# Softmax bounds of a per-channel attention stage: computed from the signs of the queries on GpSimd and TensorE instead of on VectorE, with key scans out of PSUM and another table of ScalarE's own exponentials

## The chip, the cores and the metric

One core of a Trainium2 chip runs the whole program. The metric is the device time of one execution in microseconds (us), as the median of the runs. Engines: PE is TensorE, DVE is VectorE, ACT is ScalarE, POOL is GpSimd, SP is SyncE, which only issues transfers here.

## The reference

Four layers, each an attention and a feed-forward with a layer norm behind it, on 4 batches of 512 positions of width 128. The change touches only the attention of layer 3:

```python
Q = (x @ Wq + bq).reshape(b, s, H, C) * inv_sqrt_c      # H = 16 heads, C = 64 channels
K = (x @ Wk + bk).reshape(b, s, H, C)
V = (x @ Wv + bv).reshape(b, s, H, C)
scores = jnp.einsum('bshq,bshk->bshqk', Q, K)            # an outer product per position and head
scores = jnp.where(triu(ones((C, C)), 1), -inf, scores)  # channel q sees channels k <= q
w = jax.nn.softmax(scores, axis=-1)
attn = jnp.einsum('bshqk,bshk->bshq', w, V).reshape(b, s, HID)
return attn @ Wo + bo
```

Each position attends among its own 64 channels, so there are 64 x 64 / 2 products per head and position, and no large matmul.

## The kernel before, in words

Layers 0 to 2 come first, then a loop over the 4 batches holds layer 3's attention, the **channel stage** (channel_pe, channel_act, channel_pool and channel_dve, L1580, L1632, L1683, L1707), and the routing of the last feed-forward; then come the experts. In a batch the stage goes over 4 **tiles** (tt) of 128 positions, one position per partition. The 64 queries of a head lie last channel first; half 1 of them is channels 31 to 0, half 0 is channels 63 to 32.

A tile has 18 **steps** (NC = 18; EARLY = 6, LATE = 14), each a chunk of up to 1536 (key, query, head) triples per partition:

- POOL multiplies query and key (the product, L1699) into one of five buffers D3. It waits until the chunk five before has been weighed and summed.
- DVE subtracts the query's bound, an upper limit of its scores, held in psM (subtract, L1749), two steps ahead of the step in hand.
- ACT takes the exponential (L1668).
- PE sums the exponentials over keys by transposing matmuls into psD (the denominator, L1567 in sum_chunk, counted by den).
- DVE multiplies them by the values, held in psV (weigh, L1763), into one of two buffers W3.
- PE sums those into psA (the numerator, L1567, num).

The highest 8 channels of half 0, the **own** ones (OWN = 8), take another way: ACT computes exp(key x query - bound) itself, query as the scale and minus the bound, NB, as the bias: 8 x 16 = 128 small instructions per tile (own_scores, L1658) into the buffer EA. OWN_AT (L1499) deals them out to steps 1 to 14, 9 or 10 each. When all 128 are there, PE sums them in four parts (own_den, L1576: two parts at step 15, two at 16), DVE weighs them (L1769: two parts at step 16, two at 17), and PE sums them (own_num, L1576: two parts at step 17, two at step 0 of the next tile). The next tile's first own exponential waits for the last of own_num, because EA is one buffer.

The **bound** of a query q is max(q x PMX, q x PMN): PMX and PMN are the running maximum and minimum of the keys, two scans on DVE (scan_keys, L1722) over a by-head copy KH of the keys. maxima (L1725) then makes it for one half in three DVE instructions (L1735, L1736, L1737), and for half 0 makes NB as well (L1741). For the next tile, the projections of K and Q go through one bank on PE (fill_qk, L1539) at steps 8 to 11; ACT moves them out at steps 9 to 12 (move_qk: copy L1640, and for K the by-head copy L1644); DVE scans at step 12, makes the bounds of half 1 at step 14 and those of half 0 at step 0 of the next tile, for which ACT copies queries into psM at step 17 (L1672). finish (L1777, L1783) divides a half. rstd_pool, stats and scale normalise the tile before.

The order of all this is written out by hand: on each engine a loop over steps issues what the constants name, and engines meet in semaphores counted up. An engine does its own list strictly in turn.

## Time and profile before

| | us |
|---|---|
| median of 3 runs (3172.16 to 3179.82) | 3172.32 |
| the profiled execution | 3174.18 |
| its span | 3169.8 |
| channel stage of one batch, from the first scan to the last tile's own normalisation (1479.1 to 1858.2 in the first) | 379.1 |
| DVE busy in it | 354.5 |
| PE busy in it | 305.4 |
| ACT busy in it | 278.9 |
| POOL busy in it | 273.7 |

A batch's pass is 402.8 us long (the scans of the first two batches start at 1479.10 and 1881.93), so the four passes are half of the span. Times inside the trace are us from the start of the span. In a line of the timeline, the first number is the start, the second the duration of the instructions merged in it; overlapping ends make durations a little longer than the distance from start to start. What stands in brackets is idle time before it and who ended it.

### The profile page before, as it was taken

Reading aid. Unit: us, or ns where it says so; the run is one execution under the profiler, and the core shown is the slowest. Engines: PE = TensorE matmul, PEld = TensorE weight load, DVE = VectorE, ACT = ScalarE, POOL = GpSimd, SP = SyncE. Lnnn points to the kernel's source line nnn. Section 1 sums busy time; section 2 is a strip of 40 time slices with the busy share of each in tenths; the row PEclk is TensorE's granted clock in tenths of the full one; section 3 lists DMA queues with packets and bytes.
Section 4 is the critical chain, followed back from the end, with each engine's and each line's share of the span. In section 5 each row is a group of like instructions: output and inputs, shape, how many; then the busy total and the mean of one; then the engine's idle time right before and its main releaser. Section 6 shows DMA issues by size and latency. Waiting matters only on the chain. (4 is left out here: it accounts for less than half of the span.)

```text
span 3169.8 us, 52042 instructions
## 1 busy us (share of the span) xinstructions
PE 2604.1 (82%) x19172; PEld 2064.7 (65%) x19172; DVE 2241.0 (71%) x4180; ACT 1852.8 (58%) x4363; POOL 1560.7 (49%) x1473
## 2 busy tenths in 40 slices
PE   5998899889987998697888878888778887688867
PEld 2565556555655565596777767777667777677756
DVE  3358335933593359335999969999699996999964
ACT  2546454644454445323788738877398774877743
POOL 1322222232323232315887728877288762887725
PEclk9999899989998999798999989999999999899989
DMA  9100100010000000292000000000000000000005
GB/s 252 33 1 1 45 1 1 1 38 7 1 1 25 20 1 1 74 322 88 4 8 1 1 5 4 8 1 1 4 5 8 1 1 5 4 8 1 1 24 168
DMA packets 75380, 93.27 MB, mean 29 GB/s; under 512 B 9324, under 2 KB 61339, under 8 KB 74984
## 3 DMA queue, kind: packets, MB, share of 16 engines
q1 hardware_dynamic: 42836, 60.98, 6.1%
q10 hardware_dynamic: 27092, 18.49, 2.5%
q0 software_dynamic: 5184, 10.29, 1.0%
q8 instruction: 160, 2.62, 0.3%
q14 instruction: 108, 0.88, 0.1%
HBM read 61.58 MB, written 28.62 MB: 28 GB/s over the span
## 5 line engine op out<-in xcount | busy, mean ns | idle before, releaser
L1699 POOL TENSOR_TENSOR arena<-arena 128x1536 f32<-128x1536 f32 (+9 forms) x480 | 1037.4, 2189 | 290.6 <-DVE arena L1763 244.1
L1567 PE MATMUL psum<-ident,arena 128*128 128x128 f32 (+7 forms) x7168 | 874.7, 280 | 297.1 <-ACT arena L1668 288.8
L1567 PEld LDWEIGHTS psum<-ident,arena 128*128 128x128 f32 (+7 forms) x7168 | 798.1, 138 | 404.7 <-ACT arena L1668 356.2
L1658 ACT ACTIVATE arena<-arena 128x64 f32<-128x64 f32 (+7 forms) x2048 | 708.2, 485 | 121.1 <-PE psum L1576 121.1
L1763 DVE TENSOR_TENSOR arena<-arena,psum 128x1536 f32<-128x1536 f32 (+9 forms) x480 | 494.1, 1061 | 52.2 <-ACT arena L1668 44.5
L900 POOL TENSOR_SCALAR arena<-arena 128x512 f32<-128x512 f32 (+3 forms) x512 | 265.0, 537 | 504.6 <-DVE arena L863 504.4
L1668 ACT ACTIVATE arena<-arena 128x1536 f32<-128x1536 f32 (+2 forms) x288 | 407.2, 1417 | 179.5 <-DVE arena L1749 179.5
L1749 DVE TENSOR_TENSOR arena<-arena,psum 128x1536 f32<-128x1536 f32 (+9 forms) x480 | 493.1, 1061 | 14.3 <-POOL arena L1699 12.5
L821 ACT ACTIVATE arena<-arena 128x512 f32<-128x512 f32 (+3 forms) x512 | 281.7, 552 | 187.1 <-DVE arena L856 187.1
L517 POOL TENSOR_SCALAR veps<-mv 128x1 f32<-128x1 f32 x112 | 21.7, 194 | 542.7 <-DVE mv L512 538.1
L774 PEld LDWEIGHTS psum<-ident,arena 128*128 128x128 f32 x1280 | 145.5, 147 | 168.0 <-ACT arena L832 79.6
L774 PE MATMUL psum<-ident,arena 128*128 128x128 f32 x1280 | 190.7, 291 | 67.8 <-ACT arena L832 38.8
L1576 PE MATMUL psum<-ident,arena 128*128 128x128 f32 (+7 forms) x2048 | 234.0, 273 | 0.0
L1576 PEld LDWEIGHTS psum<-ident,arena 128*128 128x128 f32 (+7 forms) x2048 | 223.4, 138 | 1.2
L732 PE MATMUL psum<-arena 64*128 64x256 f32 (+3 forms) x1024 | 189.6, 476 | 10.0 <-DVE arena L856 8.1
L856 DVE CUSTOM_DVE_ANT_0 arena<-psum,cmask 128x384 f32<-128x384 f32 (+3 forms) x256 | 112.0, 488 | 119.9 <-PE psum L732 119.9
L790 PE MATMUL psum<-arena 128*64 128x128 f32 x2560 | 184.1, 286 | 0.4
L790 PEld LDWEIGHTS psum<-arena 128*64 128x64 f32 x2560 | 141.2, 140 | 30.1 <-issue 27.7
L538 ACT ACTIVATE xT<-psum 128x128 f32<-128x128 f32 x96 | 25.3, 277 | 222.7 <-PE psum L533 222.7
L856 DVE CUSTOM_DVE_ANT_0 arena<-psum,arena 128x512 f32<-128x512 f32 (+3 forms) x256 | 112.3, 488 | 60.5 <-PE psum L732 31.4
L500 PE MATMUL psum<-ident 128*128 128x128 f32 x976 | 135.7, 286 | 20.5 <-PEq L1828 17.7
L500 PEld LDWEIGHTS psum<-ident 128*128 128x128 f32 x976 | 129.7, 205 | 29.5 <-issue 21.5
(273 smaller groups left out, 3605.7 us busy)
## 6 DMA issues: line engine op xcount, KB each, us to landing
arena<-in_L_ffn_W SPq DMA_DIRECT2D x39, 768.0 KB
arena<-in_L_ffn_W SPq DMA_DIRECT2D x23, 514.0 KB
rows_d<-xrow ACTq DMA_DIRECT2D x1, 9504.0 KB, 54.2
y_d<-cmask SPq DMA_DIRECT2D x4, 2304.0 KB, 12.3
arena<-rows_d SPq DMA_DIRECT2D x62, 66.0 KB, 3.6
y_d<-arena POOLq DMA_DIRECT2D x39, 64.0 KB, 4.9
arena<-in_L_ffn_h_w ACTq DMA_DIRECT2D x2, 1024.0 KB
wa<-in_L_attn_W_attn ACTq DMA_DIRECT2D x1, 1536.0 KB
```

Of the source, the lines that this page charges most:

```text
L500: nc.tensor.matmul(psum[:, bank, 0:P], ident[:], ident[:], start=True, stop=True)
L774: last = nc.tensor.transpose(GX[:, half, c:c + P], two(PRG[b % 4])[:, half, c:c + P], ident[:])
L790: last = nc.tensor.matmul(bank[half * HD:(half + 1) * HD, j * P:(j + 1) * P], V[:, c:c + HD], pt[:, half, j * g.n + kt * P:j * g.n + (kt + ...
L821: nc.scalar.activation(pr, pr, ACT.Exp, bias=nb[:, u:u + 1], scale=-1.0, accum_out=rsum[:, u:u + 1]).then_inc(s["probs"], 1)
L900: nc.gpsimd.tensor_scalar(pr, pr, rinv[:, u:u + 1], 1.0, ALU.mult, ALU.mult).then_inc(s["scaled"], 1)
L1567: last = nc.tensor.matmul(ps[ch.half][0:rows, to:to + P], buf[:, c:c + rows], ident[:], start=first, stop=False, is_transpose=True, skip_g ...
L1576: last = nc.tensor.matmul(ps[0][0:rows, 0:P], EA[:, k * NH * OWN:k * NH * OWN + rows], ident[:], start=False, stop=k == HD - 1, is_transpo ...
L1658: nc.scalar.activation(by_key[:, 0:HD - r, j], keys[:, h, 0:HD - r], ACT.Exp, bias=NB[:, j:j + 1], scale=Q3[tt % 2][:, j:j + 1]).then_inc( ...
L1668: nc.scalar.activation(D3[n % 5][:, 0:cols], D3[n % 5][:, 0:cols], ACT.Exp).then_inc(s["e"], 1)
L1699: last = nc.gpsimd.tensor_tensor(of_piece(D3[n % 5], piece), q, keys_on(K3[tt % 2], k, nk, w), ALU.mult)
L1749: last = nc.vector.tensor_tensor(d, d, queries_on(psM[ch.half], ch, piece), ALU.subtract)
L1763: last = nc.vector.tensor_tensor(of_piece(W3[n % 2], piece), of_piece(D3[n % 5], piece), keys_on(psV, k, nk, w), ALU.mult)
```

## The change

1. Bounds. ACT writes, beside the copy of the queries, relu(q) and relu(-q) (QS; four more instructions per tile, from the projection's bank into weights' space that is idle by then). POOL multiplies relu(q) by PMX and relu(-q) by PMN (times_pool, two instructions per half; a half in MQ), and PE takes their difference into psM with two matmuls, one against the identity and one against minus (bound_pe). maxima, the copy of queries into psM (L1672) and the wait for it are gone from DVE and ACT. NB is one more POOL instruction, the difference of two pieces of MQ.
2. Scans. ACT writes the by-head keys a second time, into psK, banks 5 and 6 of PSUM, which half 1's sums leave idle from its finish on; the scans read psK. They move from step 12 to step 11. psD's two banks change places.
3. Order. POOL makes the products of half 1 ahead of its step 16, those of half 0 and NB ahead of its step 0; PE makes the bounds at step 14 and at step 0. In the first tile of a batch POOL makes all of them behind its second chunk.
4. Own exponentials. They lie on steps 2 to 15 instead of 1 to 14: 11 per step, but 3, 3, 6 and 6 on the four steps with moves.

```diff
-        psD = [psum[:, 6, :], psum[:, 7, :]]
+        psD = [psum[:, 7, :], psum[:, 6, :]]
+
+        psK = psum[:, 5:7, :].rearrange("p a n -> p (a n)")
...
-        SCAN, MAX_1 = EARLY + 6, EARLY + 8
+
+        SCAN, TIMES_1, BOUND_1 = EARLY + 5, NC - 2, NC - 4
+        TIMES_0, BOUND_0 = 0, 0
...
-        OWN_STEPS = range(1, NC - 3)
-        OWN_AT = {c: own[len(own) * j // len(OWN_STEPS):len(own) * (j + 1) // len(OWN_STEPS)] for j, c in enumerate(OWN_STEPS)}
+
+        OWN_AT, done = {}, 0
+        for c in range(2, NC - 2):
+            n = (11, 3, 3, 6, 6)[MOVE_AT[c] + 1 if c in MOVE_AT else 0]
+            OWN_AT[c] = own[done:done + n]
+            done += n
+        assert done == len(own)
...
+        def bound_pe(pe, tt, half):
+            pe.wait_ge(c3["mq"], 2 * tt + 2 - half)
+            if half == 0 and tt > 0:
+                pe.wait_ge(c3["d"], tt * NC)
+            nc.tensor.matmul(psM[half], ident[:], MQ[half][0], start=True, stop=False)
+            nc.tensor.matmul(psM[half], minus[:], MQ[half][1], start=False, stop=True).then_inc(c3["m"], 1)
...
+                if c == BOUND_0 and tt > 0:
+                    bound_pe(pe, tt, 0)
+                if c == BOUND_1 and tt + 1 < NT:
+                    bound_pe(pe, tt + 1, 1)
...
+                if j >= 2:
+                    if tt > 0:
+                        act.wait_ge(s["mq"], 2 * tt + 2 - j)
+                    for to, sign in zip(QS[j - 2], (1.0, -1.0)):
+                        nc.scalar.activation(to, qk_bank(tt, j), ACT.Relu, scale=sign)
...
                 if j < 2:
-                    by_head = KH[tt % 2].rearrange("p (h c) -> p c h", h=NH)[:, j * HD // 2:(j + 1) * HD // 2, :]
-                    nc.scalar.activation(by_head, qk_bank(tt, j).rearrange("p (c h) -> p c h", h=NH), ACT.Copy, scale=HD ** -0.5)\
-                        .then_inc(s["kh"], 1)
+                    if tt > 0:
+                        act.wait_ge(s["attn"], 2 * tt - 1)
+                    for to in (KH[tt % 2], psK):
+                        by_head = to.rearrange("p (h c) -> p c h", h=NH)[:, j * HD // 2:(j + 1) * HD // 2, :]
+                        last = nc.scalar.activation(by_head, qk_bank(tt, j).rearrange("p (c h) -> p c h", h=NH), ACT.Copy,
+                                                    scale=HD ** -0.5)
+                    last.then_inc(s["kh"], 1)
...
-                if c == Q0_AT and tt + 1 < NT:
-                    act.wait_ge(s["qk_sb"], 4 * tt + 8)
-                    act.wait_ge(s["d"], (tt + 1) * NC)
-                    nc.scalar.activation(psM[0], Q3[(tt + 1) % 2][:, 0:HB_], ACT.Copy).then_inc(s["q_ps"], 1)
...
+        def times_pool(pool, tt, half):
+            s = c3
+            pool.wait_ge(s["scan"], tt + 1)
+            pool.wait_ge(s["qk_sb"], 4 * tt + 4)
+            if tt > 0:
+                pool.wait_ge(s["m"], 2 * tt - half)
+            r = slice(half * HD // 2, (half + 1) * HD // 2)
+            for to, q, a in zip(MQ[half], QS[half], (PMX, PMN)):
+                keys = a.rearrange("p (h c) -> p c h", h=NH)[:, ::-1, :][:, r, :]
+                last = nc.gpsimd.tensor_tensor(to.rearrange("p (c h) -> p c h", h=NH),
+                                               q.rearrange("p (c h) -> p c h", h=NH), keys, ALU.mult)
+            last.then_inc(s["mq"], 1)
+            if half == 0:
+                pool.wait_ge(s["mq"], 2 * tt + 2)
+                if tt > 0:
+                    pool.wait_ge(s["own"], tt * len(own))
+                nc.gpsimd.tensor_tensor(NB, MQ[0][1][:, 0:NH * OWN], MQ[0][0][:, 0:NH * OWN], ALU.subtract).then_inc(s["neg"], 1)
...
+                if n == 2:
+                    times_pool(pool, 0, 1)
+                    times_pool(pool, 0, 0)
+                if c == TIMES_0 and tt > 0:
+                    times_pool(pool, tt, 0)
+                if c == TIMES_1 and tt + 1 < NT:
+                    times_pool(pool, tt + 1, 1)
...
-                    last = nc.vector.tensor_tensor_scan(dst, f[:], KH[tt % 2], 0.0, ALU.add, op)
-                then(last)
-
-            def maxima(tt, half):
...
+                    last = nc.vector.tensor_tensor_scan(dst, f[:], psK, 0.0, ALU.add, op)
+                last.then_inc(s["scan"], 1)
...
+                if c == 0:
+                    dve.wait_ge(s["m"], 2 * tt + 1)
+                if c == EARLY:
+                    dve.wait_ge(s["m"], 2 * tt + 2)
```

**ACT, steps 10 and 11 of the first tile and the head of step 12.** L1668 (L1708 in the change) is the chunk's exponential, L1658 (L1698) an own one, L1640 (L1676) the copy, L1644 (L1683) the by-head copy, L1675 a relu. Before:

```order
L1668 ACTIVATE arena<-arena 128x1536
L1640 ACTIVATE arena<-psum 128x512
L1644 ACTIVATE arena<-psum 128x32x16
L1658 ACTIVATE arena<-arena 128x59 x9
L1668 ACTIVATE arena<-arena 128x1536
L1640 ACTIVATE arena<-psum 128x512
L1658 ACTIVATE arena<-arena 128x59 x5
L1658 ACTIVATE arena<-arena 128x58 x4
L1668 ACTIVATE arena<-arena 128x1536
```

Now:

```order
L1708 ACTIVATE arena<-arena 128x1536
L1676 ACTIVATE arena<-psum 128x512
L1683 ACTIVATE arena<-psum 128x32x16
L1683 ACTIVATE psum<-psum 128x32x16
L1698 ACTIVATE arena<-arena 128x59 x3
L1708 ACTIVATE arena<-arena 128x1536
L1675 ACTIVATE wa<-psum 128x512 x2
L1676 ACTIVATE arena<-psum 128x512
L1698 ACTIVATE arena<-arena 128x59 x6
L1708 ACTIVATE arena<-arena 128x1536
```

A move of keys has one more instruction, a move of queries two more, and the own exponentials left out there stand in the other steps.

**POOL, the turn from a tile to the next** (steps 16, 17, 0; L1699, in the change L1760, is a chunk's product, L1728 the products for the bounds, L1735 NB). Before:

```order
L1699 TENSOR_TENSOR arena<-arena 128x1024 [waits c3_den,c3_w]
L1699 TENSOR_TENSOR arena<-arena 128x512
L1699 TENSOR_TENSOR arena<-arena 128x768 [waits c3_den,c3_w]
L1699 TENSOR_TENSOR arena<-arena 128x1024 [waits c3_den,c3_w,c3_qk_sb]
L1699 TENSOR_TENSOR arena<-arena 128x512
```

Now:

```order
L1728 TENSOR_TENSOR wo<-wa,arena 128x512 [waits c3_m,c3_qk_sb,c3_scan]
L1728 TENSOR_TENSOR wo<-wa,arena 128x512
L1760 TENSOR_TENSOR arena<-arena 128x1024 [waits c3_den,c3_w]
L1760 TENSOR_TENSOR arena<-arena 128x512
L1760 TENSOR_TENSOR arena<-arena 128x768 [waits c3_den,c3_w]
L1728 TENSOR_TENSOR wa<-wa,arena 128x512 [waits c3_qk_sb,c3_m,c3_scan]
L1728 TENSOR_TENSOR wa<-wa,arena 128x512
L1735 TENSOR_TENSOR arena<-wa 128x128 [waits c3_own,c3_mq]
L1760 TENSOR_TENSOR arena<-arena 128x1024 [waits c3_den,c3_w]
```

Ahead of the next tile's first product there now stands NB, which waits for all own exponentials of the tile in hand.

## Rows read from the trace of the kernel before

**Rows 1.** Busy time by engine, one whole turn of a tile (stretch, us, PE, PEld, DVE, ACT, POOL, PEclk, DMA, GB/s)

```profile
1678.89:1770.47 91.58, 75.59 (x610) 67.31 (x609) 88.75 (x81) 70.62 (x154) 65.89 (x32) 0.98 0.00 1
```

**Rows 2.** Groups by line and shape, DVE: busy, mean ns of one, idle before

```profile
L1735 DVE TENSOR_TENSOR arena<-psum,arena 128x512 f32<-128x512 f32 x32 | 33.4, 1044 | 0.3
L1736 DVE TENSOR_TENSOR psum<-psum,arena 128x512 f32<-128x512 f32 x32 | 33.4, 1043 | 0.0
L1737 DVE TENSOR_TENSOR psum<-psum,arena 128x512 f32<-128x512 f32 x32 | 22.4, 699 | 1.1
L1741 DVE TENSOR_SCALAR arena<-psum 128x128 f32<-128x128 f32 x16 | 4.7, 291 | 0.6
```

**Rows 3.** The scans' line: ns min/median/max; then POOL's timeline beside a scan

```profile
L1722 DVE TENSOR_TENSOR_SCAN arena<-first,arena x32: 2282/3090/4391, 1479.1 to 2937.4; 128x1024 f32<-128x1024 f32 x32
1544.58 7.24 POOL L1699 TENSOR_TENSOR arena<-arena 128x1024 f32<-128x1024 f32 x2 [1.00 <-PE psum L1567]
```

**Rows 4.** Timeline of ACT: first own exponentials of tiles, one move of keys, step 15

```profile
1496.37 3.14 ACT L1658 ACTIVATE arena<-arena 128x64 f32<-128x64 f32 x9
...
1678.89 3.16 ACT L1658 ACTIVATE arena<-arena 128x64 f32<-128x64 f32 x9 [10.00 <-PE psum L1576]
...
1713.75 0.58 ACT L1640 ACTIVATE arena<-psum 128x512 f32<-128x512 f32 x1
1714.23 1.11 ACT L1644 ACTIVATE arena<-psum 128x512 f32<-128x512 f32 x1
1715.13 3.07 ACT L1658 ACTIVATE arena<-arena 128x60 f32<-128x60 f32 x9
...
1742.24 1.48 ACT L1668 ACTIVATE arena<-arena 128x1536 f32<-128x1536 f32 x1
...
1770.47 3.16 ACT L1658 ACTIVATE arena<-arena 128x64 f32<-128x64 f32 x9 [10.00 <-PE psum L1576]
```

**Rows 5.** Groups by line and shape, ACT: by-head copy and plain write into PSUM

```profile
L1644 ACT ACTIVATE arena<-psum 128x512 f32<-128x512 f32 x32 | 34.4, 1076 | 0.0
L1672 ACT ACTIVATE psum<-arena 128x512 f32<-128x512 f32 x12 | 7.0, 584 | 0.0
```

**Rows 6.** Timeline of PE, from own_den's first part to own_num's last

```profile
1747.93 3.66 PE L1576 MATMUL psum<-ident,arena 128*128 128x128 f32 x32
1751.43 3.22 PE L1567 MATMUL psum<-ident,arena 128*128 128x128 f32 x28
...
1766.70 3.66 PE L1576 MATMUL psum<-ident,arena 128*128 128x128 f32 x32
```

**Rows 7.** Timelines of ACT and PE, end of the batch's last tile

```profile
1830.23 3.58 ACT L1668 ACTIVATE arena<-arena 128x1536 f32<-128x1536 f32 x3
1834.86 3.66 PE L1576 MATMUL psum<-ident,arena 128*128 128x128 f32 x32
```

**Rows 8.** Timelines of POOL and DVE: a batch's first product; a two-piece product; a subtraction; own parts

```profile
1480.06 27.40 POOL L1699 TENSOR_TENSOR arena<-arena 128x1024 f32<-128x1024 f32 x17 [6.37 <-ACT arena L1640]
...
1557.73 2.39 POOL L1699 TENSOR_TENSOR arena<-arena 128x1024 f32<-128x1024 f32 x1 [1.62 <-DVE arena L1763]
1557.73 3.62 POOL L1699 TENSOR_TENSOR arena<-arena 128x1024 f32<-128x1024 f32 x2 [1.62 <-DVE arena L1763]
...
1498.32 1.81 DVE L1749 TENSOR_TENSOR arena<-arena,psum 128x832 f32<-128x832 f32 x2
...
1752.74 4.47 DVE L1769 TENSOR_TENSOR arena<-arena,psum 128x2048 f32<-128x2048 f32 x2
```

**Rows 9.** Timeline of PE, and its granted clock (PEclk) over one stretch

```profile
1712.25 1.02 PE L1539 MATMUL psum<-wk,xT 128*128 128x512 f32 x2
1719.58 4.08 PE L1567 MATMUL psum<-ident,arena 128*128 128x128 f32 x24 [1.97 <-ACT arena L1668]
1809.82 2.84 PE L1567 MATMUL psum<-ident,arena 128*128 128x128 f32 x24 [1.49 <-ACT arena L1668]
1721.00:1724.40 3.40, 3.40 (x15) 2.79 (x13) 1.98 (x2) 3.40 (x11) 3.40 (x2) 0.50 0.00 0
```

More of the change, by code:

```diff
@@ L134, in transformer @@
         gb, xb = wq1, wk1
+        QS = [[wa2[:, (2 * half + j) * T:(2 * half + j + 1) * T] for j in range(2)] for half in range(2)]
+        MQ = [[wa2[:, (4 + j) * T:(5 + j) * T] for j in range(2)], [wo1[:, j * T:(j + 1) * T] for j in range(2)]]
         rows_d = nc.dram_tensor("rows_d", ((NE + 1) * REGION, ROW), FP32, kind="Internal").ap()
@@ L225, in transformer @@
         KH = [take(NH * HD) for _ in range(2)]
-        QN = take(NH * HD // 2)
-        RD = QN
+        RD = take(NH * HD // 2)
         AT = [take(NH * HD) for _ in range(2)]
@@ L487, in transformer @@
             "d", "e", "w", "den", "num", "attn", "proj", "qk", "qk_sb", "v", "kh", "prod", "chain", "rows",
-            "own", "own_den", "own_w", "own_num", "q_ps", "neg")}
+            "own", "own_den", "own_w", "own_num", "scan", "mq", "m", "neg")}
         def x_ready(eng, stage):
@@ L1586, in channel_pe @@
             pe.wait_ge(s["kh"], 2)
-            idle_work(6, 24)
+            idle_work(4, 24)
+            bound_pe(pe, 0, 1)
+            bound_pe(pe, 0, 0)
             for n in range(NALL + 1):
@@ L1590, in channel_pe @@
                 if n < NALL:
+                    if c == 0:
+                        pe.wait_ge(s["scan"], tt + 1)
                     if tt > 0 and c == 0:
@@ L1720, in scan_keys @@
                 dve.wait_ge(s["kh"], 2 * tt + 2)
+                if tt > 0:
+                    dve.wait_ge(s["mq"], 2 * tt)
                 for dst, f, op in ((PMX, first[0], ALU.max), (PMN, first[1], ALU.min)):
-                    last = nc.vector.tensor_tensor_scan(dst, f[:], KH[tt % 2], 0.0, ALU.add, op)
-                then(last)
-            def maxima(tt, half):
-                if tt == 0 or half == 1:
-                    dve.wait_ge(s["qk_sb"], 4 * tt + 4)
-                else:
-                    dve.wait_ge(s["q_ps"], tt)
-                r = slice(half * HD // 2, (half + 1) * HD // 2)
-                m, low = (a.rearrange("p (c h) -> p c h", h=NH) for a in (psM[half], QN))
-                mx, mn = (a.rearrange("p (h c) -> p c h", h=NH)[:, ::-1, :][:, r, :] for a in (PMX, PMN))
-                nc.vector.tensor_tensor(low, m, mn, ALU.mult)
-                then(nc.vector.tensor_tensor(m, m, mx, ALU.mult))
-                then(nc.vector.tensor_tensor(psM[half], psM[half], QN, ALU.max))
-                if half == 0:
-                    if tt > 0:
-                        dve.wait_ge(s["own"], tt * len(own))
-                    nc.vector.tensor_scalar(NB, psM[0][:, 0:NH * OWN], -1.0, None, ALU.mult).then_inc(s["neg"], 1)
+                    last = nc.vector.tensor_tensor_scan(dst, f[:], psK, 0.0, ALU.add, op)
+                last.then_inc(s["scan"], 1)
             def subtract(n):
-                ch = chunks[n % NC]
+                tt, c = n // NC, n % NC
+                ch = chunks[c]
                 dve.wait_ge(s["prod"], n + 1)
+                if c == 0:
+                    dve.wait_ge(s["m"], 2 * tt + 1)
+                if c == EARLY:
+                    dve.wait_ge(s["m"], 2 * tt + 2)
                 for piece in ch.pieces:
@@ L1787, in channel_dve @@
             scan_keys(0)
-            maxima(0, 1)
-            maxima(0, 0)
             subtract(0)
@@ L1794, in channel_dve @@
                 if tt > 0:
-                    if c == MAX_0:
-                        maxima(tt, 0)
                     if c == FINISH_0:
@@ L1805, in channel_dve @@
                     finish(tt, 1)
-                if tt + 1 < NT:
-                    if c == SCAN:
-                        scan_keys(tt + 1)
-                    if c == MAX_1:
-                        maxima(tt + 1, 1)
+                if c == SCAN and tt + 1 < NT:
+                    scan_keys(tt + 1)
                 if n + 2 < NALL:
```

6 lines of the change are left out of this document (4 added, 2 removed).

## The prediction, made before the changed kernel ran

> **What bounds the kernel now.** I read the busy times of one turn of a tile first. DVE is busy 88.8 of 91.6 us, PE 75.6, ACT 70.6, POOL 65.9 [rows 1]: DVE looks like the bound, and the change takes work off it. Busy time does not tell what is next, though, so I then followed the own exponentials through the timelines, since EA is one buffer and makes a closed loop from tile to tile. Two parts of it leave no room:
>
> - ACT, from a tile's first own exponential at 1678.89 to the exponential behind its last one at 1742.24, runs without a gap for 63.35 us [rows 4].
> - PE, from the first part of own_den at 1747.93, works without a gap through the sums of four steps, until the last part of own_num lets the next tile's own exponentials start at 1770.47 [rows 4, 6]: 22.54 us.
>
> They make 85.9 of the 91.6 us. The 5.7 between them are the part in which PE waited for step 15's exponential and for DVE, which was late with step 14. So DVE is the bound by less than 6 us per tile, and behind it stands a loop of ACT and PE.
>
> **DVE.** Removed per tile: two each of L1735, L1736 and L1737 and one L1741: 2 x (1.044 + 1.043 + 0.699) + 0.291 = 5.9 us [rows 2]. A scan takes 2.28 us at the least and 3.09 in the median, and a pair of product instructions on POOL beside scans 7.24 us instead of 3.62 [rows 3, 8]: the two hold each other up. With one source in PSUM I take the least time for both scans, about 1.6 us less. DVE's work falls from 88.8 to 81.3 us. If the scans keep their length it is 82.9, and nothing below changes.
>
> **ACT.** Own exponentials and chunk exponentials on the way from the first to the last own one stay the same in number (steps 3 to 15 have the same shapes as 2 to 14). Added on this way: four relus, by the copy next to them 0.48 us each from start to start (1713.75 to 1714.23), and two by-head writes into PSUM, by the by-head copy 0.90 each (1714.23 to 1715.13) [rows 4]. That is 1.9 + 1.8 = 3.7, and the way becomes 67.1 us. The copy L1672 that goes lay behind it, where ACT was idle: nothing. The by-head write is the least certain. Its strided output makes L1644 1.08 us long [rows 5] where the plain copy takes 0.58 [rows 4], and a plain write into PSUM takes 0.58 [rows 5]. So it costs between 0.48 and 0.90; I take the strided row, since the stride stays. The Trainium skill ("ScalarE: Activation LUTs", the step by step on the pipeline) says that ScalarE writes PSUM faster than SBUF; the plain rows show 0.58 and 0.58, so no difference. By that rule the sum would be up to 3.4 us per batch lower, at the low end of my range.
>
> **PE.** own_den still waits for all 128, and now starts as soon as the last is out: step 15's own sums and step 14's numerator (half of a 28-matmul row of 3.2 us each, some 3.2 together [rows 6]) fit into the 3.8 us in which ACT does 11 own exponentials after step 15's exponential (3.16 us for 9 [rows 4]). From there to the next own exponential PE's list is what it was: 22.5 us. The bounds add two matmuls per half, four passes of 512 columns, about 2.0 us (1.02 for two passes of this size [rows 9]); the ones of half 0 stand behind own_num, those of half 1 in step 14, where PE now has 2.8 + 2.0 in a step of 5.0 us. Both beside ACT's work: nothing, while the clock is full.
>
> **The loop then takes** 67.1 + 0.2 (end of the last own one) + 22.5 = 89.8 us, more than DVE's 81.3. DVE's saving of 7.5 buys 1.8 per turn. In the tail DVE's own path must not be longer: NB waits for the last own exponential, and step 0's product is queued behind it on POOL. From there 0.5 (NB) + 3.6 (product) + 1.8 (subtract) + 1.8 (weigh 16) + 4.4 (two weighings of own parts) + 1.8 + 0.9 (weigh 17) + 4.4 = 19.2, and 1.8 for PE's last part: 21.0, hidden by 22.5 with little to spare. (4.4 is a pair of L1769, 1.8 a two-piece instruction [rows 8], 0.9 half of one, since chunk 17 has half the columns.) POOL's products for the bounds are ready before: it waits for step 12's move at most, and PE needs them at step 14.
>
> A batch, from the first own exponential (1496.37) to the last tile's own_den (1834.86), was 338.5 us [rows 4, 7]. Now: three turns of 89.8, and the last tile's way without moves, 59.8 (1770.47 to 1830.23) + 0.2: 329.4. **That is 9.1 us less.**
>
> **The head of a batch gives it back.** In the first tile everything stands in a row. POOL began its first product at 1480.06, right behind ACT's moves [rows 8]; these are 3.7 us longer: 1483.8. Two chunks of 3.62: 1491.0. Then come four products of 512 for the bounds. A plain one is 3.62 - 2.39 = 1.23 us [rows 8], but these read the keys with a stride. DVE pays for that 1.044 against 0.699 (1.5 times [rows 2]), ACT 1.8 times [rows 4, 5]. I take DVE's ratio, since it is an instruction with the same two inputs: 1.83, and 7.3 in all (4.9 to 8.9). NB 0.5, the product of step 2 3.6: 1502.4. Subtract 1.8 [rows 8], exponential 1.5: the first own one starts at 1505.7 instead of 1496.37, partly because it is now step 2's. **9.3 us later** (7 to 11). Behind the last own_den PE's list is as before.
>
> **Sum:** +9.3 - 9.1 = +0.2 per batch, 0.8 in four; against the profiled execution's 3174.2 this gives 3175.0. The median of the runs shown is 1.9 below that execution, hence 3173.
>
> **The rivals.**
>
> 1. *The clock makes PE late on the loop (slower).* A plain step now has 11 own exponentials, so it is 5.0 us long where it was 4.33 (2.84 + 1.49 idle [rows 9]), and PE idles 2.1 in it. Before 1719.58 PE had idled 1.97 us, and a little later the granted clock was 0.5, the lower level of 1.2 GHz: 24 matmuls took 4.08 instead of 2.84 us (4.51 in another tile); behind the 1.49 us gaps it stayed at the full 2.4 GHz [rows 9]. If this falls on step 14, with its bounds, own_den starts up to 1.7 us late; on step 8 the first move of keys waits. It decides from the point at which PE's step of 2.8 + 2.0 us becomes longer than ACT's 5.0: at any stretch of low clock there. Price: 1.7 us in each of the four tiles, 27 in all, together with 1 to 2 per batch at the head: 3173 + 27 = 3200 at full effect, 3187 at half. For it: the idle row. Against: the low stretches were short and few, and most steps have slack behind them.
> 2. *The loop is lighter (faster).* By-head writes at 0.48, plain products at 1.23: 0.8 less in each of three turns and at the head, 2.4 less there: 5.7 per batch, 23 in all: 3150.
> 3. *DVE alone bounds (faster).* If the ACT stretch could start earlier or be thinner than I read it, DVE's 7.5 would come out in 16 tiles less the head's 9 in 4: 3172 - 120 + 37 = 3089. Against it stand both gapless stretches; I can't see what would shorten them.
> 4. *POOL is held by DVE (slower).* The Trainium skill ("Perfetto Trace Analysis", Optimizing Scalar/DVE Operations) warns that work moved from DVE to GpSimd may not help, as the two share a read port. As a mechanism here: each product for a bound would wait for a DVE instruction of up to 1.8 us, at the head 4 of them: +7 per batch, 3201. Against: product pairs beside running subtractions and weighings keep 3.62 us, only the scans stretch them [rows 3, 8].
> 5. *The change doesn't do what it says:* the scans still hold up POOL from PSUM. DVE has 8 us of room; the time stays at the forecast, so this is in its chance.
>
> **The numbers.** A change of 0.3% (9.5 us) is about what a measurement can tell from no change. Forecast (within 0.3%): 0.38. Rival 1: 0.25, rival 2: 0.22, rival 3: 0.08, rival 4: 0.07. Faster 0.30, same 0.38, slower 0.32. The time is the forecast's, 3173. The range reaches to rival 2's 3150 below and to rival 1's 3200 above; beyond it lie rival 3 and what is worse than rivals 1 and 4.
>
> **What the changed profile would show.** Step by step: maxima gone from DVE and its busy share in a turn down from 97% to about 90%; idle DVE before weigh, ended by ACT's exponential; scans 2.3 us each and the product beside them 3.6; a turn of 89.8 us, made of 67 us of ACT without a gap from own to own and 22.5 of PE; the first own exponential of a batch about 29.5 us behind ACT's first move of keys, where it was some 20 (1476.2 to 1496.37). Wrong: DVE busy above 95% with turns near 82 (rival 3); own_den starting over 0.5 us behind the last own exponential, with PE busy before it at a clock of 0.5 (rival 1); products of 512 above 2.2 us (rival 4); the tail above 22.5 with PE waiting for own_w (POOL's NB too late).

## The result, and the profile after

| | before | changed | ratio, 95% interval |
|---|---|---|---|
| first comparison, 12 runs each | 3173.87 us (3167.02 to 3181.19) | 3166.53 (3160.09 to 3175.27) | 0.9975 [0.9964, 0.9985] |
| once more, 13 and 8 runs | 3174.61 | 3166.48 | 0.9971 [0.9958, 0.9983] |
| profiled execution: span, own time | 3169.8, 3174.2 | 3158.5, 3160.09 | |

The change makes the kernel 7 to 8 us faster. That is inside the forecast's 0.3% and its range, but both intervals exclude no change, so the net of "+0.2 per batch" was wrong in sign. The two profiled executions differ by more, 11.3 us of span, and part of that is not the change's: the first batch's first move already comes at 1470.93 instead of 1476.17, while the changed kernel's second profile has a span of 3170.3 with the same times in the stage.

The turn of a tile, answering to [rows 1] (us, then busy time of PE, PE's weight loads, DVE, ACT and POOL with instructions, granted clock, DMA):

```profile
1677.59:1767.54 89.95, 79.58 (x617) 70.39 (x616) 81.74 (x74) 73.36 (x160) 67.73 (x37) 0.96 0.00 1
```

DVE has fallen from 97% of the turn to 91% (81.74; forecast 81.3). The same turn in ACT's timeline and in PE's (start us, length, engine, line, operation, tiles, count, idle time before and what ended it), answering to [rows 4, 6]:

```profile
1677.59 3.83 ACT L1698 ACTIVATE arena<-arena 128x64 f32<-128x64 f32 x11 [0.73 <-PE psum L1599]
...
1713.46 1.09 ACT L1683 ACTIVATE arena<-psum 128x512 f32<-128x512 f32 x1
1714.32 0.72 ACT L1683 ACTIVATE psum<-psum 128x512 f32<-128x512 f32 x1
1714.94 1.14 ACT L1698 ACTIVATE arena<-arena 128x60 f32<-128x60 f32 x3
...
1721.63 1.08 ACT L1675 ACTIVATE wa<-psum 128x512 f32<-128x512 f32 x2
1722.59 0.60 ACT L1676 ACTIVATE arena<-psum 128x512 f32<-128x512 f32 x1
...
1744.71 2.24 ACT L1708 ACTIVATE arena<-arena 128x1536 f32<-128x1536 f32 x2
...
1767.54 3.83 ACT L1698 ACTIVATE arena<-arena 128x64 f32<-128x64 f32 x11 [0.25 <-PE psum L1599]
```

```profile
1744.94 3.71 PE L1599 MATMUL psum<-ident,arena 128*128 128x128 f32 x32 [0.36 <-ACT arena L1698]
1748.49 3.22 PE L1590 MATMUL psum<-ident,arena 128*128 128x128 f32 x28
...
1763.76 3.66 PE L1599 MATMUL psum<-ident,arena 128*128 128x128 f32 x32
```

What to see: ACT's way from own to own is 67.1 us (forecast 67.1), own_den starts 0.05 us behind the end of the last own exponential, where it had been 4.8 to 5.6 us behind in the kernel before, and 22.6 us later the next tile begins. The write into psK takes 0.62 from start to start (1714.32 to 1714.94; forecast 0.90), a relu 0.48 (two in 0.96).

The head of the first batch, in the timelines of ACT, POOL, PE and DVE, answering to [rows 8]:

```profile
1470.93 0.60 ACT L1676 ACTIVATE arena<-psum 128x512 f32<-128x512 f32 x1 [1.22 <-PE psum L1553]
...
1498.60 3.81 ACT L1698 ACTIVATE arena<-arena 128x64 f32<-128x64 f32 x11
```

```profile
1477.90 7.10 POOL L1760 TENSOR_TENSOR arena<-arena 128x1024 f32<-128x1024 f32 x4 [9.45 <-ACT arena L1676]
1484.96 2.98 POOL L1728 TENSOR_TENSOR wo<-wa,arena 128x512 f32<-128x512 f32 x2
1487.91 2.98 POOL L1728 TENSOR_TENSOR wa<-wa,arena 128x512 f32<-128x512 f32 x2
1490.97 0.46 POOL L1735 TENSOR_TENSOR arena<-wa 128x128 f32<-128x128 f32 x1
1491.39 8.96 POOL L1760 TENSOR_TENSOR arena<-arena 128x896 f32<-128x896 f32 x5
```

```profile
1488.00 2.07 PE L1575 MATMUL psum<-wo,ident 128*128 128x512 f32 x2 [7.45 <-POOL wo L1728]
```

```profile
1491.89 5.28 DVE L1799 TENSOR_TENSOR arena<-arena,psum 128x1024 f32<-128x1024 f32 x6 [12.53 <-PE psum L1576]
```

The row of POOL is there as forecast: two chunks, four bound products, NB, the product of step 2. A bound product takes 1.49 us, not 1.83, and the first own exponential comes 27.7 us behind the first move where it was 20.2: 7.5 later, not 9.3. PE's first bound matmuls, behind 7.45 us of idling, take 2.07 us a pair against 1.02 later in the batch: the clock's lower level (granted 0.50 there). This does show, by little: DVE starts its subtractions only behind them, at 1491.89, and does three in a row (the x6 above, two pieces each). The third, which the first own exponential waits for, starts at 1495.36, 0.4 us after POOL's product of step 2 was out (1494.97).

**Two numbers** read every run below. The *body* of a batch goes from its first own exponential to the last tile's own_den (mean of four batches); the *head* from there to the next batch's first own exponential (mean of three). Before: 338.5 + 64.3 = 402.8 us. Changed: 329.5 + 71.6 = 401.1. So the body gained 9.0 and the head gave back 7.3; -1.7 per batch, -6.8 in four, is most of the measured 7 to 8 us.

### The profile page after: what moved, and what is told of

Read it like the earlier page. It is cut to its first block and busy times, and to the rows that moved or that the text cites. A ratio compares the mean times of both kernels' runs of the same rounds, so it can differ in the third digit from the quotient of the medians.

```text
span 3158.5 us, 52419 instructions
## 1 busy us (share of the span) xinstructions
PE 2661.1 (84%) x19300; PEld 2087.2 (66%) x19300; DVE 2126.5 (67%) x4069; ACT 1897.2 (60%) x4447; POOL 1601.9 (51%) x1553
## 5 line engine op out<-in xcount | busy, mean ns | idle before, releaser
L1760 POOL TENSOR_TENSOR arena<-arena 128x1536 f32<-128x1536 f32 (+9 forms) x480 | 977.4, 2071 | 157.1 <-DVE arena L1813 115.1
L1698 ACT ACTIVATE arena<-arena 128x64 f32<-128x64 f32 (+7 forms) x2048 | 709.8, 492 | 4.9 <-PE psum L1599 4.9
L1708 ACT ACTIVATE arena<-arena 128x1536 f32<-128x1536 f32 (+2 forms) x288 | 408.3, 1425 | 255.4 <-DVE arena L1799 255.4
L504 PE MATMUL psum<-ident 128*128 128x128 f32 x976 | 136.4, 286 | 22.6 <-PEq L1871 17.5
```

What stands on the lines that cost most here:

```text
L504: nc.tensor.matmul(psum[:, bank, 0:P], ident[:], ident[:], start=True, stop=True)
L1698: nc.scalar.activation(by_key[:, 0:HD - r, j], keys[:, h, 0:HD - r], ACT.Exp, bias=NB[:, j:j + 1], scale=Q3[tt % 2][:, j:j + 1]).then_inc( ...
L1708: nc.scalar.activation(D3[n % 5][:, 0:cols], D3[n % 5][:, 0:cols], ACT.Exp).then_inc(s["e"], 1)
L1760: last = nc.gpsimd.tensor_tensor(of_piece(D3[n % 5], piece), q, keys_on(K3[tt % 2], k, nk, w), ALU.mult)
```

## The experiments

Each ratio is to the kernel before, run beside it.

| run | time us | ratio, 95% interval | body | head |
|---|---|---|---|---|
| e1 one tile more | 3177.02 | 1.0013 [1.0001, 1.0026] | 338.5 | 64.3 |
| e4 changed + DVE work | 3159.91 | 0.9952 [0.9934, 0.9969] | 328.6 | 71.8 |
| e5 changed, old table | 3235.53 | 1.0186 [1.016, 1.0211] | 346.1 | 70.0 |
| e6 changed, even table | 3178.06 | 1.0008 [0.9994, 1.0022] | 331.7 | 71.8 |
| e3 changed, scans from SBUF | 3162.51 | 0.9971 [0.9957, 0.9986] | 329.1 | 71.8 |
| e8 changed, other tail | 3174.55 | 0.9997 [0.9982, 1.0012] | 330.6 | 71.6 |
| e9 changed, other head | 3169.04 | 0.9981 [0.9967, 0.9995] | 345.8 | 56.3 |
| e2 relus on DVE, step 14 | 3206.31 | 1.0107 [1.0076, 1.0137] | 339.9 | 70.9 |
| e10 relus in 13 and 14 | 3143.72 | 0.99 [0.9887, 0.9914] | 325.4 | 70.5 |
| e11 e10, scans from SBUF | 3194.49 | 1.0055 [1.0041, 1.007] | 335.1 | 72.5 |
| e12 relus in 13 | 3145.02 | 0.9914 [0.9898, 0.9931] | 325.7 | 71.0 |
| e13 e12, head's products on DVE | 3170.79 | 0.9985 [0.9974, 0.9995] | 325.2 | 76.9 |
| e14 changed, head's products on DVE | 3159.89 | 0.9952 [0.9936, 0.9968] | 328.9 | 70.2 |
| e7 before, new table | 3145.09 | 0.9906 [0.9892, 0.9921] | 329.8 | 66.1 |
| **e15 before, table and banks** | **3118.39** | **0.9821 [0.9807, 0.9834]** | 324.2 | 65.0 |

**Is DVE still the bound, and is it the layout?** The first kernel is the one before with the tile `minus` and its one DVE operation; the second, the changed one with more work on DVE, computes reciprocals that nobody reads:

```diff
+        minus = sb("minus", P)
+            nc.vector.tensor_scalar(minus[:], ident[:], -1.0, None, ALU.mult)
```

> The kernel before with the tile minus and its one DVE instruction and nothing else of the change: every later tile of SBUF lies 512 bytes further on. The channel stage accounts for some 1.0 us per batch of the change's gain, 4 in all; the median ratio stands for 7.9. Theory A (the rest is scatter of the clock phases in unchanged code): ratio 1.000 within 0.1%, turns of a tile as before (91.1 to 91.6 us). Theory B (the shifted layout speeds up the layers ahead of the stage): ratio about 0.9987, with the stage's turns unchanged and the passes of layers 0 to 2 one us shorter each.

> The change with a reciprocal of 32 columns, of no use, behind the weighing in steps 3 to 13 on DVE: 11 per tile, some 0.35 us each, 3.9 per tile. Loop theory: DVE has 8 us of room per turn, so turns stay at 89.2 to 90.0 and the total within 3 us of the change. DVE theory: 3.9 x 16 = 62 us slower.

The shift of addresses gives nothing: body and head are those of before. And DVE's extra work (11 reciprocals of 0.35 us in each tile, 3.8 us, in steps 3 to 13) costs nothing: 3159.91 is no slower than the changed kernel. DVE doesn't bound it there.

**The table of own exponentials.** First the changed kernel with the old table (steps 1 to 14, evenly), then with an even one over 2 to 15:

```diff
-            n = (11, 3, 3, 6, 6)[MOVE_AT[c] + 1 if c in MOVE_AT else 0]
+        OWN_STEPS = range(1, NC - 3)      # e6: range(2, NC - 2)
+        OWN_AT = {c: own[len(own) * j // len(OWN_STEPS):...] for j, c in enumerate(OWN_STEPS)}
```

> The change with the own exponentials dealt out as before (9 or 10 in each of steps 1 to 14). Loop theory: the last own one now comes ahead of step 15's exponential, after which PE has 3.2 us of sums before own_den; so the gap between ACT's stretch and PE's tail grows from 0.3 to about 4.5 us and the turn to about 94; at the head the first own one comes a step earlier (about 1.5 us). Per batch 3 x 4.2 + 4.2 - 1.5 = 15 us slower, 60 in all against the change, so slower than the kernel before. Rival (the table is neutral, DVE's saving alone made the gain): within 5 us of the change.

> The changed kernel with the own exponentials dealt evenly (9 or 10 a step) over the steps 2 to 15, moves or not. Theory A (the loop): the stretch has the same instructions and keeps 66.7; the two steps of the queries' moves last about 1.7 us longer and those of the keys' 3, plain ones 0.6 less, which nothing on the path feels; step 15 gives PE 3.1 us instead of 3.8 for 3.2 us of work, so own_den is late by 0.1 to 0.6; turns 89.5 to 90.2, all in all within 10 us of the changed kernel. Rival S (few beside the moves is what pays, since late moves hold up PE's q and k products and the bounds): turns over 91, over 15 us slower. Rival C (the long plain steps of 11 make PE idle and lower its clock): own_den is late less often, turns 89.2, some 5 us faster.

With the old table own_den starts 4.5 us late again and most turns are 93.7: 69 us slower than the changed kernel. This also says what the gap in the kernel before was made of. There own_den was 4.8 to 5.6 us late. Here DVE has the changed kernel's lighter work, 82 us a turn, and 4.5 us of lateness are still there. They are step 15's exponential and the sums behind it, which the old table puts between the last own exponential and own_den. PE's timeline of the kernel before, then of this one (its last own exponential ends at 1667.90):

```profile
1743.77 1.97 PE L1567 MATMUL psum<-ident,arena 128*128 128x128 f32 x16 [1.80 <-ACT arena L1668]
1746.57 1.53 PE L1567 MATMUL psum<-ident,arena 128*128 128x128 f32 x12 [0.83 <-DVE arena L1763]
```

```profile
1669.28 3.28 PE L1586 MATMUL psum<-ident,arena 128*128 128x128 f32 x28
1672.39 3.66 PE L1595 MATMUL psum<-ident,arena 128*128 128x128 f32 x32
```

So in the kernel before, what DVE can have cost there is the rest, 0.3 to 1.1 us a turn (0.83 in the line above), though it was busy for 97% of the turn.

The even table costs 12 us more than the changed one, a little over the 10 that theory A allowed, and not by its mechanism: the turns are mostly 90.1 and own_den is on time, but ACT's way is 0.8 longer. Its early steps of 9 are too short for DVE, which has a reciprocal there, and ACT waits; plain steps of 11 cover it:

```profile
2011.41 3.13 ACT L1694 ACTIVATE arena<-arena 128x63 f32<-128x63 f32 x9
2015.14 1.06 ACT L1704 ACTIVATE arena<-arena 128x1024 f32<-128x1024 f32 x1 [0.60 <-DVE arena L1795]
```

So neither of the rivals S and C came: the moves have little to do with it.

**The scans' source.** The changed kernel without the writes to psK:

```diff
-                    for to in (KH[tt % 2], psK):
+                    for to in (KH[tt % 2],):
...
-                    last = nc.vector.tensor_tensor_scan(dst, f[:], psK, 0.0, ALU.add, op)
+                    last = nc.vector.tensor_tensor_scan(dst, f[:], KH[tt % 2], 0.0, ALU.add, op)
```

> The change with its scans back on the by-head keys in SBUF and without ACT's second by-head write. Loop theory (a turn is ACT's own-to-own stretch plus PE's 22.5): ACT loses 2 x 0.61 = 1.2 us per tile, so turns fall from 89.8 to 88.6, though the scan pair grows from 4.5 back to 6.6 us and DVE to about 83; per batch 3.7 us less in the turns and up to 2 more at the head, 2 to 4 less: 8 to 15 us in all against the change. DVE theory (VectorE's work still sets the turn): turns grow by the 2.1 us of the scans.

The expected 8 to 15 us did not come: 3162.51 can't be told from the changed kernel's 3166.5, and body and head together are 400.9 us against 401.1. Its later turns are 88.3 to 89.3 us, the first of each batch 90.1 to 90.6, where ACT waits 1.56 us for DVE behind the scans: what ACT saves, DVE loses there. DVE's timelines of this kernel and of the changed one, two scans each:

```profile
1547.69 8.81 DVE L1783 TENSOR_TENSOR_SCAN arena<-first,arena 128x1024 f32<-128x1024 f32 x2
```

```profile
1719.40 4.46 DVE L1785 TENSOR_TENSOR_SCAN arena<-first,psum 128x1024 f32<-128x1024 f32 x2 [0.21 <-ACT psum L1683]
```

With both sources in SBUF a pair takes up to 8.8 us beside POOL's products; with one in PSUM 4.4 to 4.5 in every run.

**Tail and head in another order.** e8: v's product out of PE's tail, step 16 weighed before the subtraction for step 18. e9, in a batch's first tile: bounds' products ahead of the chunks', the first 22 own exponentials ahead of the chunk ones.

```diff
+                if c == 0 and tt > 0:
+                    fill_v(pe, tt, 0)
-                if c == V0_AT and tt + 1 < NT:
...
-                if n + 2 < NALL:
+                if n + 2 < NALL and c != NC - 2:
```

> The changed kernel with PE's tail shortened: the v product of the next tile's half 0 is taken out of the step behind own_den and put behind own_num, and DVE weighs step 16 and the own parts before it subtracts for step 18. Theory A (PE's tail of 22.5 us is part of the loop): the way from own_den to the next own exponential gets shorter by that product, 0.9 us, to 21.7; turns 88.4 to 89.0; some 10 us less in all. Rival W (behind it DVE's weighings are next, late by as much): PE waits in the tail, and the way stays 22.3 or more, no change within 5 us. Rival R: it gets longer, since the subtraction for the next tile's first steps comes 4 us later and holds up ACT's exponential before its first own one: 10 to 20 us slower.

```diff
-                if n == 2:
-                    times_pool(pool, 0, 1)
+                if n == 0:
                     times_pool(pool, 0, 0)
+                    times_pool(pool, 0, 1)
...
+            own_scores(0, -1)
```

> The changed kernel with another order in the first tile of a batch alone: POOL makes the bounds' products of half 0 as soon as the first query move is out and those of half 1 next, ahead of its first product of a chunk, and ACT does the first 22 own exponentials as soon as NB is there, ahead of its first chunk exponential. Theory A (in the head everything stands in a row, and ACT waits there): the first own exponential comes some 11 us earlier, but the chunks follow in ACT's list; the tile's last own exponential comes 3 to 5 us earlier, some 12 to 18 us less in all. Rival H: the head is bound by POOL's products and DVE's subtractions, which now start 6 us later: no change, or slower by up to 3 us per batch, 12 us in all.

Both moved what they should and lost it next door. In e8 PE's way shrank to 21.7 us, but the next tile's first weighing now waits for v, and ACT's way in each later tile is 1.5 us longer; instead of 10 us less, the run took 8 more than the changed kernel, and neither rival had this cause. PE's timeline, then DVE's:

```profile
1681.47 1.02 PE L1557 MATMUL psum<-wv,xT 128*128 128x512 f32 x2
```

```profile
1682.58 1.82 DVE L1811 TENSOR_TENSOR arena<-arena,psum 128x1024 f32<-128x1024 f32 x2 [5.07 <-issue]
```

In e9 the first own exponential came 15.3 us earlier in the pass (head 56.3), but the body grew by 16.3: the first tile's own_den now stood 8.8 to 10.5 us behind its last own exponential. In the head the chunks through POOL and DVE set the pace, not the own exponentials. Rival H held.

**The relus off ACT.** e2 does all four on DVE in step 14, e10 two in step 13 and two in 14, e12 all in 13:

```diff
-                    for to, sign in zip(QS[j - 2], (1.0, -1.0)):
-                        nc.scalar.activation(to, qk_bank(tt, j), ACT.Relu, scale=sign)
...
+                    for to, sign in zip(QS[half], (1.0, -1.0)):
+                        last = nc.vector.tensor_scalar(to, Q3[tt % 2][...], sign, 0.0, ALU.mult, ALU.max)
```

> The changed kernel with the four relus of the queries on DVE (tensor_scalar out of Q3 in SBUF, in step 14, a step in which DVE now waits for ACT) instead of on ACT beside the moves. Theory A (the loop: ACT from own to own, then PE's 22.5 us): the stretch loses 1.9 us (four of 0.48 from start to start) and is 64.8 instead of 66.7, turns 87.4 to 87.9 instead of 89.2 to 89.9; three turns a batch and the head's moves also 1.9 shorter, at most 7.6 us per batch, 20 to 30 us in all against the changed kernel (3137 to 3147). Rival D (DVE is still the bound or near it): no gain, or slower by DVE's extra 4 to 5 us per tile, up to 70 us. Rival P (PE's bounds in step 14 come late since the relus now do): own_den starts more than 1 us behind the last own exponential and half or more of the gain is gone.

> The four relus on DVE again, but those of half 1, for which POOL waits with its products, in step 13, right behind the weighing of step 12, and those of half 0 in step 14. Theory A (in the run with all four in step 14 the loop's ACT part did shrink to 64.8, and the loss came from POOL, which began the bounds' products 9 us later and so the products of the next steps, then DVE, then PE): POOL now starts them at most 3 us later than in the changed kernel, own_den is late by under 1 us, turns 87.4 to 88.5, 3140 to 3152. Rival D (DVE's 1.4 us of relus on the way of the steps 13 to 15 hold up PE whatever their place): own_den late by 2 us or more, turns 90 or more, no gain.

> All four relus on DVE in step 13, behind the weighing of step 12, while POOL still waits for them, so that no pair of them stands beside a product of POOL (in the run with two in step 13 and two in step 14 the first pair took 0.76 us and the second 3.88). Theory A (the loop of ACT and PE, if DVE is not held up): ACT's part 64.8, own_den late by under 0.6 us, turns 87.4 to 88.0, 2 to 3 us less per batch than with the relus split, 3130 to 3140. Rival P (POOL's later start, 0.7 us, counts as much): turns 88.4, no change against the split relus (3144).

In e2 ACT's way shrank to about 64.8 as expected, but own_den came 4.2 to 5.6 us late. POOL had waited for the relus:

```profile
2160.24 3.02 POOL L1723 TENSOR_TENSOR wo<-wa,arena 128x512 f32<-128x512 f32 x2 [11.44 <-issue]
```

That is 7 us before the last own exponential ends (2167.5); in the changed kernel it is 17. Early relus (e10, e12) undo it: turns 88.0 to 88.6, 22 us less than the changed kernel, as theory A said for e10. e12 missed its 3130 to 3140 by 5, and its rival P (no change against e10) is what came: its relus together are short, but own_den is 0.6 to 1.1 late all the same. In e10 the second pair meets a running product of POOL (DVE's timeline, then POOL's):

```profile
2041.46 0.76 DVE L1788 TENSOR_SCALAR wa<-arena 128x512 f32<-128x512 f32 x2
2045.53 3.87 DVE L1788 TENSOR_SCALAR wa<-arena 128x512 f32<-128x512 f32 x2
```

```profile
2045.34 5.75 POOL L1755 TENSOR_TENSOR arena<-arena 128x1024 f32<-128x1024 f32 x3
```

The relus of the second pair take 2.46 and 1.49 us instead of 0.42. Each ends 0.3 us behind one of POOL's instructions (at 2047.99 and 2049.40; POOL's end at 2047.70 and 2049.12).

Then both savings of ACT together:

> The run before this one and the scans out of KH in SBUF, without the two writes to psK. Theory A: ACT's part of the loop is 3.1 us shorter than in the changed kernel, 63.6; turns 86.2 to 87.5, 3130 to 3145. Rival B (scans from SBUF and POOL's products hold each other up again, which with less room on DVE now shows): the scans take 3 to 4 us each, own_den is late by 2 us or more, no gain against the run with the relus early alone.

Rival B held, and by more than it said. Each edit alone was neutral or better, together they are 51 us slower than e10. The scans take 8.0 to 8.9 us in two tiles of three and the relus' second pair 3.9. DVE, with its room used up, holds up the loop: ACT's way grows to 67.2 in the first tile, where ACT waits 3.45 us for DVE behind the scans, and own_den is 2 to 4 us late.

**The head's products on DVE.** e14 is the changed kernel, e13 is e12, both with the first tile's bound products and NB on DVE:

```diff
-                if n == 2:
-                    times_pool(pool, 0, 1)
-                    times_pool(pool, 0, 0)
...
+            times_dve()
```

> The changed kernel with the head's products of the bounds on DVE alone (relus stay on ACT). Theory A (the head gives back what the body gains, by POOL's four products and NB, 6.4 us): the first own exponential 5 to 6.5 us earlier than in the changed kernel, body the same (turns 89.2 to 90), 20 to 26 us less in all, 3140 to 3147. Rival C as above: under 2 us per batch.

> The run before this one, and in the first tile of a batch the four products of the bounds and NB on DVE, right behind the scans and relus, beside POOL's first products. Theory A (the head's row of POOL: two chunks, four products of the bounds, NB, then the product of step 2): the first own exponential comes 4 to 6.5 us earlier than in the run before, 16 to 26 us less in all, 3110 to 3125. Rival C (DVE's relus and products read SBUF beside POOL's products and both are held up): the pair of scans stays 4.5, but relus and products take 8 us or more instead of 5.7 and POOL's products over 3.7 a chunk; the gain is under 2 us per batch.

Rival C held: beside POOL's products DVE's own take 3.75 and 5.20 us a pair, where POOL needs 2.98.

```profile
1885.94 3.75 DVE L1841 TENSOR_TENSOR wo<-wa,arena 128x512 f32<-128x512 f32 x2
1889.62 5.20 DVE L1841 TENSOR_TENSOR wa<-wa,arena 128x512 f32<-128x512 f32 x2
```

The head is 1.4 us shorter in e14 than in the changed kernel, and 5.9 longer in e13 than in e12, where relus (6.63 us for four) stand ahead of them.

**Part by part from the other side.** The changed kernel once more (a2), the kernel before with the new table alone (e7), and with table and banks (e15: psK written by ACT, scans out of it and at step 11 as in the change, the maxima left on DVE):

```diff
+            n = (11, 3, 3, 6, 6)[MOVE_AT[c] + 1 if c in MOVE_AT else 0]      # e7 and e15
...
+        psD = [psum[:, 7, :], psum[:, 6, :]]                                  # e15 alone
+                    for to in (KH[tt % 2], psK):
+                    last = nc.vector.tensor_tensor_scan(dst, f[:], psK, 0.0, ALU.add, op)
```

> The changed kernel once more, beside the others of this call. Theory A (the channel stage pays back 1.5 us per batch, 6 to 7 in all): ratio to the kernel before 0.9975 to 0.9985. Rival N (the difference first measured was chance, as the two profiled executions already differed by 5 us before the channel stage): ratio 0.9990 to 1.0010.

> The kernel before, with the new table of own exponentials alone (steps 2 to 15, few beside the moves); the maxima stay on DVE. Theory A (two limits close together): the loop of ACT and PE would allow 63.5 + 22.6 = 86.1 us, but DVE has 88.8 us of work, which is next: turns 88.8 to 91.4, DVE without idle time; in the head of a batch the first own exponential is one product later (3.6 to 5 us); all in all 3165 to 3190. Rival L (the loop alone bounds, DVE's busy time has room in it): turns of 86 to 87, 45 us faster than the kernel before.

> The kernel before with two of the change's three parts: the new table of own exponentials, and the scans out of two idle PSUM banks, filled by ACT. The bounds stay maxima on DVE, so POOL's row in the head and ACT's relus are not there. Theory A (with the table alone the scans stand beside POOL's products and take 5.3 to 8.9 us a pair, which makes DVE the bound, turns 86.7 to 92.1; out of PSUM they take 4.5): ACT's part 63.5 + 1.2 = 64.8, own_den late by under 1 us, turns 87.3 to 88.3; the head is 1.2 us longer than with the table alone; 387 to 392 us per batch, 3115 to 3132. Rival D (DVE's 85 to 86 us of work with the maxima is still in the way at each tile's start and end): turns 89 to 90, own_den late by 2 us, no change against the table alone (3145).

The repeat gave 0.9971, so the small gain is real. The rest is the finding of the study. **The table alone takes 29.5 us off, table and banks 55.9, all three parts 8.** e7 was expected at 3165 to 3190 and missed that by 20: the truth lay between its two theories. With the table alone the limit is DVE with its scans, in turns of 86.7 to 92.1 us (e7, DVE's timeline):

```profile
1938.39 8.93 DVE L1726 TENSOR_TENSOR_SCAN arena<-first,arena 128x1024 f32<-128x1024 f32 x2
```

With the banks a pair takes 4.46, ACT's way is 64.8 and own_den is 0.05 to 1.2 us late; turns are 87.4 to 88.6. It is the source that does it and not step 11: e3 scans at step 11 from SBUF, and its pairs take up to 8.8. The timelines of e15 (DVE's, then PE's):

```profile
2055.44 1.06 DVE L1747 TENSOR_TENSOR arena<-psum,arena 128x512 f32<-128x512 f32 x1
2104.52 4.46 DVE L1733 TENSOR_TENSOR_SCAN arena<-first,psum 128x1024 f32<-128x1024 f32 x2 [0.18 <-ACT psum L1654]
```

```profile
2040.70 3.71 PE L1581 MATMUL psum<-ident,arena 128*128 128x128 f32 x32 [0.36 <-ACT arena L1669]
```

The maxima are still there and cost nothing that shows. Those of half 0 (2055.44) stand in the tail, in which the own exponentials wait for PE; those of half 1 (2031.56) stand in step 14, and ACT goes on beside them without a gap. The best turns, 87.4, are just 64.8 + 22.6, and in one whose own_den is 1.2 late the granted clock had fallen to 0.50 before it (1649.03 to 1651.03). The sign bounds, which take these 5.9 us off DVE, add 5.2 us per batch to the body (three turns with 1.9 us of relus on ACT's way: 5.7) and 6.6 to the head (four products, 5.9, on POOL's row): 11.8 x 4 = 47 us, and 3166.5 - 3118.4 = 48.

These prices hold in this order of adding. Taken out of the finished change instead, the table is worth 69 us (e5) and the banks nothing (e3): with the sign bounds DVE has room for the longer scans, and with the maxima it has not.

## Why the prediction was right or wrong

- **The loop behind DVE:** right. A turn of the changed kernel is ACT's way plus PE's 22.5 us, and it came at 89.2 to 90.0 for 89.8.
- **"So DVE is the bound by less than 6 us per tile": wrong.** Of the 5.7 us between the two gapless parts, some 4.5 belonged to the old table (e5 keeps them with DVE relieved), and only about 1 to DVE. The loop was the bound already, with DVE close behind it, as e7 shows with the new table. The prediction had the table's new place in its sum, but gave the credit to DVE.
- **ACT's way:** 67.1 for 67.1 in the turn shown, partly by luck. The psK writes were taken 0.28 us each too long (0.62 for 0.90). Without gaps the way is 66.4 to 66.6; a wait for PE's product (0.47 in this turn) fills it up.
- **The body:** 9.0 less for 9.1 forecast, by the same luck: ways about 0.4 us shorter than forecast, against own_den late by 0.5 to 1.2 us in some tiles.
- **"The head of a batch gives it back": the step whose sum failed.** The first own exponential comes 7.5 us later in the first batch, where 9.3 was forecast. The mis-sized terms are the bound product (1.49 for 1.83: 1.3 us over four; DVE's stride ratio doesn't hold for POOL, 1.49 / 1.23 = 1.2) and the psK writes (first product 6.97 us behind the first move, before 3.89: 3.1 for 3.7). The row also left out that DVE waits for PE's bounds, which cost the 0.4 us seen above. Over the three heads 7.3 us are given back, and +0.2 per batch becomes -1.7.
- **The size of the psK write:** the prediction set aside that a write into PSUM could be the lighter one, since plain rows show 0.58 and 0.58. Those two rows differ in their source as well (L1640 reads PSUM, L1672 reads SBUF), so they could not say it. With the same source the by-head write takes 0.70 us into PSUM and 1.09 into SBUF.
- **"DVE's saving of 7.5 buys 1.8 per turn"** named the wrong cause. Most of the body's gain is the table's: e7 has a body of 329.8, the changed kernel 329.5. I counted parts together and never asked what each is worth without the others. Of the 3.7 us added to ACT's way, the relus' 1.9 were a price of 5.2 us per batch for work that DVE does beside the loop at no cost that shows (e15).
- **Rival 1, the clock:** it does make PE late, by 0.5 us in four tiles and by 1.2 in the last of two batches, not by 1.7 in each. Ahead of one of either kind the granted clock was 0.50 (1648.48 to 1650.48 and 1825.41 to 1827.41). Its price of 3200 also left out the 1 to 2 us per batch at the head that it names. **Rival 2** is what happened, at a third of its size: by-head writes and products were lighter (0.62 and 1.49), but not as light as 0.48 and 1.23. **Rival 3** is out (e4). **Rival 4** is out as priced: POOL's bound products take 1.49 us each in the head, where DVE is idle, and no more than 1.60 in the turns beside DVE's work. The lock shows the other way round, in the scans of e3, e7 and e11, the relus of e10 and the products of e14. The Trainium skill ("SBUF — State Buffer", SBUF: two separate sides) says that the pair of ports that DVE and GpSimd share is held for a whole instruction, by a DVE operation with two SBUF inputs or in a two-port mode, or by a GpSimd one, and that the loser blocks. The traces agree: in e10 a pair of relus takes 0.76 us with POOL waiting and the other 3.87 beside its products. **Rival 5** is out: with psK every pair of scans takes 4.46 us in the changed kernel, and a product of 1536 columns on POOL beside them 3.48, as elsewhere.
- **Left open:** whether another order of the head than those of e9 and e14, or any other order of e15's head, is worth more. The banks without the new table, and the sign bounds without the rest, were not run. Why the changed kernel with DVE's idle filled (e4) comes out 0.2% below the changed kernel is not settled; the intervals touch.

## What to carry to other kernels

Split a change with several parts before pricing it as one: added one after another, one part paid 29 us, the next 27, and the third cost 48, and their sum looked like nothing. Say in which order a price was taken, since another order gives other prices (69 and nothing for the first two, out of the finished change). An engine that is busy for 97% of a turn need not bound it; follow the buffer that closes the loop, and ask what each wait on it is made of. Work taken off the busiest engine is worth only what that loop leaves, and it costs if the engine that gets it is on the loop (ACT was). When DVE and GpSimd run side by side, look at where DVE's sources lie: one in PSUM kept the scans at 4.5 us a pair instead of up to 9.1, worth 27 us while DVE had no room and nothing once it had.

## What the runs showed of the hardware

- Two scans of 1024 columns take 4.40 to 4.47 us with one source in PSUM, whatever POOL does. With both in SBUF they take 4.46 at the least, and up to 8.8 (e3) and 9.1 (e7) beside POOL's products.
- Two tensor_scalar operations of 512 columns, SBUF to SBUF: 0.76 us on DVE alone, 3.87 beside a POOL product.
- A by-head (strided) copy of 512 columns by ACT out of PSUM takes 1.09 us into SBUF and 0.70 into PSUM. Plain ones take 0.58, from PSUM into SBUF [rows 4] and from SBUF into PSUM [rows 5]. I had not expected the strided two to differ. No run has a plain copy with the same source into both, so how much of the 0.39 us is the stride's is open.
- A product of 512 columns on POOL with one strided input takes 1.49 us from start to start, 1.2 times a plain one (1.23, from [rows 8]).
- Beside POOL's products, each of two relus on DVE ended 0.3 us after one of POOL's instructions (e10).
